# A four-layer graph network on one core: layer-norm sums accumulated while the rows are written, variances on ScalarE, and the relation turned by a relay through DRAM

## What was changed

The two-pass variance replaces bn_stats. VectorE's operation that writes the residual sum now also accumulates the sum of each row (where one operation wrote both halves, two do). GpSimd makes the negative mean from it (`center`), ScalarE squares the centred row into a buffer that is free and accumulates the variance (`squares`), and GpSimd goes on as before. The relation gets a relay of its own from the second turn on: a VectorE block transpose, one DMA out and four back into SQ, from which ScalarE takes the squares. The TensorE product of layer 1 no longer waits for these sums after the first turn. All engines and the DMA queue have new orders of steps, also in the first turns, with other numbers of filler matmuls (`hold_clock`), and four turns are written out ahead of the loop instead of five.

```diff
+        SQUARE_SHARE = (D ** -0.5, 0.5 * D ** -0.5)
+        LAYER_EPS = (EPS, 0.25 * EPS, 4 * EPS)
...
-                once(sp, h[b]["yo_ready"], g)
+                once(sp, h[b]["mean3"], g)
...
+            def rel_out(g, b):
+                sp.wait_ge(f[b]["rel_masked"], 2 * g + 1)
+                spread(rel_kept[b], SQ[b], f[b]["rel_moved"])
+            def rel_regroup(g, b):
+                sp.wait_ge(f[b]["rel_moved"], MOVES * (g - 1) + SPREAD)
+                fetch(SQ[b], rel_kept[b], f[b]["rel_moved"])
...
             def l1_out(g, b):
-                pe.wait_ge(s["norm_ready"], 2 * g + 2)
+                first(pe, g, s["norm_ready"], 2)
...
-            turn_wa(); l0_s2_rows(0, 0); turn_matrix("adjT"); l0_s2_rows(0, 1); turn_matrix("gqk")
-            turn_matrix("wv"); hold_clock(pF[1], 16); l0_turn(0, 0); l0_turn(0, 1); l0_attend(0, 0); turn_matrix("u3"); turn_matrix("w4")
-            l0_attend(0, 1); l0_project(0, 0); l0_project(0, 1); hold_clock_after("adjT", pA[0], 24); x1_to_T(0, 0); l0_s2_rows(1, 0); turn_flags()
-            l1_y(0, 0); hold_clock(pA[0], 10); l1_v(0, 0); turn_matrix("w34"); l0_s2_rows(1, 1); l1_relation(0, 0); x1_to_T(0, 1)
-            turn_matrix("w5"); l1_turn_rel(0, 0); l1_y(0, 1); l1_out(0, 0); turn_matrix("u5"); l1_v(0, 1)
-            l0_attend(1, 0); l1_relation(0, 1); l0_project(1, 0)
+            turn_wa(); turn_matrix("adjT"); l0_s2_rows(0, 0); turn_matrix("gqk"); l0_s2_rows(0, 1)
+            turn_matrix("wv"); hold_clock(pF[1], 40); l0_turn(0, 0); turn_matrix("u3"); hold_clock(pF[1], 3); l0_turn(0, 1); l0_attend(0, 0); l0_attend(0, 1)
+            l0_project(0, 0); l0_project(0, 1); hold_clock(pF[1], 44); x1_to_T(0, 0); turn_matrix("w4"); l0_s2_rows(1, 0); turn_flags()
+            hold_clock_after("adjT", pA[0], 4); l1_y(0, 0); hold_clock(pA[0], 10); l1_v(0, 0); l0_s2_rows(1, 1); x1_to_T(0, 1); hold_clock(pA[0], 5); l1_relation(0, 0); turn_matrix("w34")
+            turn_matrix("w5"); l1_y(0, 1); l1_turn_rel(0, 0); turn_matrix("u5"); l1_v(0, 1); l1_out(0, 0)
+            l1_relation(0, 1)
...
+            def square_sums(o, src, small, sums, which, ready):
+                for k in range(NT):
+                    last = act.activation(o[:, k, :], src[:, k, :], ACT.Square, bias=small[:, 2, k:k + 1],
+                                          scale=SQUARE_SHARE[which],
+                                          accum_out=sums[:, k, 1:2])
+                last.then_inc(ready, 1)
+            def squares(g, b, layer):
+                s = f[b]
+                if layer == 0:
+                    act.wait_ge(s["rstd0"], 4 * g + 1)
+                    once(act, s["y_ready"], 2 * g - 1)
+                    square_sums(X1[b], Y0[b], ln0[b], mv0[b], 0, s["mean0"])
+                elif layer == 1:
+                    act.wait_ge(s["rstd_ready"], 8 * g + 1)
+                    square_sums(X2[b], Y[b], ln[b], mv[b], 0, s["mean_ready"])
+                else:
+                    act.wait_ge(s["rstd_ready"], 8 * g + 5)
+                    square_sums(XB[b], Y[b], ln[b], mv[b], 1, s["mean_ready"])
+            def squares3(g, b):
+                act.wait_ge(h[b]["rstd3"], 4 * g + 1)
+                square_sums(XR[b], YO[b], ln3[b], mv3[b], 0, h[b]["mean3"])
...
             def l1_norm(g, b):
                 s = f[b]
-                act.wait_ge(s["front_psum"], in_bank(g, "relT"))
+                if isinstance(g, int) and g == 0:
+                    act.wait_ge(s["front_psum"], in_bank(g, "relT"))
+                    turned = pF[b][:, :].rearrange("p (i n) -> p i n", i=NT)
+                else:
+                    act.wait_ge(s["rel_moved"], MOVES * g)
+                    turned = SQ[b]
                 for i in range(NT):
-                    act.activation(SQ[b][:, i, :], pF[b][:, i * N:i * N + N], ACT.Square,
+                    act.activation(SQ[b][:, i, :], turned[:, i, :], ACT.Square,
...
-            def statistics(rows_of, count, sums, means, n, done):
-                for k in range(count):
-                    dve.bn_stats(sums[:, k, :], rows_of[:, k, :]).then_inc(done, 1)
-                dve.wait_ge(done, 2 * count * n + count)
-                dve.memset(scratch[:, 0:1], 0.0)
-                for k in range(count):
-                    dve.bn_aggr(means[:, k, :], sums[:, k, :]).then_inc(done, 1)
...
-                dve.scalar_tensor_tensor(flat(Y0[b]), flat(E[b]), -1.0, flat(X0[b]), ALU.add,
-                                         ALU.add).then_inc(s["y0_ready"], 1)
+                for k in range(NT):
+                    last = dve.scalar_tensor_tensor(Y0[b][:, k, :], E[b][:, k, :], -1.0, X0[b][:, k, :], ALU.add,
+                                                    ALU.add, accum_out=mv0[b][:, k, 0:1])
+                last.then_inc(s["y0_ready"], 1)
...
+            def rel_blocks(g, b):
+                s = f[b]
+                dve.wait_ge(s["rel_masked"], 2 * g)
+                dve.wait_ge(s["part_hi"], parted(g, "xT1"))
+                dve.transpose(blocks_by_target(SQ[b]), blocks(rel[b])).then_inc(s["rel_masked"], 1)
...
-                                                    dinv[:, k:k + 1], XB[b][:, k, :], ALU.mult, ALU.add)
+                                                    dinv[:, k:k + 1], XB[b][:, k, :], ALU.mult, ALU.add,
+                                                    accum_out=mv[b][:, k, 0:1])
...
-                    dve.tensor_tensor(flat(YO[b]), flat(YO[b]), flat(XR[b]), ALU.add).then_inc(h[b]["yo_ready"], 1)
-                    return
-                dve.wait_ge(h[b]["state_psum"], in_state(g, 2, "hN"))
-                once(dve, h[b]["out_moved"], OUT_MOVES * g)
-                dve.tensor_tensor(flat(YO[b]), pA[b][:, :], flat(XR[b]), ALU.add).then_inc(h[b]["yo_ready"], 1)
+                    rows = YO[b]
+                else:
+                    dve.wait_ge(h[b]["state_psum"], in_state(g, 2, "hN"))
+                    once(dve, h[b]["out_moved"], OUT_MOVES * g)
+                    rows = pA[b][:, :].rearrange("p (k d) -> p k d", k=NT)
+                for k in range(NT):
+                    last = dve.scalar_tensor_tensor(YO[b][:, k, :], rows[:, k, :], 1.0, XR[b][:, k, :], ALU.mult,
+                                                    ALU.add, accum_out=mv3[b][:, k, 0:1])
+                last.then_inc(h[b]["yo_ready"], 1)
...
-            def shift_and_scale(small, means, e, factor, ready, done):
-                pool.tensor_tensor(small[:, 2, :], means[:, :, 0], minus_one[:, :], ALU.mult).then_inc(ready, 1)
-                pool.tensor_scalar(small[:, 0, :], means[:, :, 1], e, factor, ALU.add, ALU.mult).then_inc(ready, 1)
+            def minus_mean(small, sums, which, ready):
+                pool.tensor_tensor(small[:, 2:4, :], sums[:, :, 0].unsqueeze(1).broadcast_to([P, 2, NT]),
+                                   parts[:, which, :, :], ALU.mult).then_inc(ready, 1)
+            def shift_and_scale(small, sums, which, ready, done):
+                pool.tensor_tensor(small[:, 0, :], sums[:, :, 1], eps[:, which, :], ALU.add).then_inc(ready, 1)
                 pool.wait_ge(ready, done + 2)
                 pool.tensor_tensor(small[:, 1, :], small[:, 0, :], minus_half[:, :], ALU.pow).then_inc(ready, 1)
                 pool.wait_ge(ready, done + 3)
-                pool.tensor_tensor(small[:, 3, :], small[:, 2, :], small[:, 1, :], ALU.mult).then_inc(ready, 1)
+                pool.tensor_tensor(small[:, 3, :], small[:, 3, :], small[:, 1, :], ALU.mult).then_inc(ready, 1)
+            def center(g, b, layer):
+                if layer == 0:
+                    pool.wait_ge(f[b]["y0_ready"], g + 1)
+                    minus_mean(ln0[b], mv0[b], 0, f[b]["rstd0"])
+                else:
+                    pool.wait_ge(f[b]["y_ready"], 2 * g + layer)
+                    minus_mean(ln[b], mv[b], layer - 1, f[b]["rstd_ready"])
+            def center3(g, b):
+                pool.wait_ge(h[b]["yo_ready"], g + 1)
+                minus_mean(ln3[b], mv3[b], 0, h[b]["rstd3"])
...
-            with pe.Fori(5, G) as i:
+            with pe.Fori(4, G) as i:
```

More of the change, by code:

```diff
@@ L81, in four_layer_gnn_kernel @@
         minus_half = sb("minus_half", [P, NT])
-        minus_one = sb("minus_one", [P, NT])
+        parts = sb("parts", [P, 2, 2, NT])
+        eps = sb("eps", [P, 3, NT])
         slope = sb("slope", [P, NT])
-        scratch = sb("scratch", [P, 1])
         flags = sb("flags", [P, 1])
@@ L210, in in_bank @@
         def in_bank(g, what):
-            return (len(BANK) - 1) * g + BANK.index(what) + 1
+            if isinstance(g, int) and g == 0:
+                return BANK.index(what) + 1
+            kept = [x for x in BANK if x not in ("xT1", "relT")]
+            return len(kept) * g + 2 + kept.index(what) + 1
         def parted(g, what):
@@ L685, in first_turns @@
[L685 to L689, removed]
@@ L992, in l1_rel_hi @@
                 s = f[b]
-                act.wait_ge(s["rel_masked"], g + 1)
```

(156 more changed lines are left out.)

718 lines of the change are left out of this document (301 added, 417 removed).

## The computation

```python
def _layernorm(x): return (x - mean(x)) / sqrt(var(x) + 1e-5)       # over the last axis

# layer 0: attention.  h = x W;  e = leaky_relu(s1_i + s2_j) * adj;  out = elu(softmax(e) h + beta h)
# layer 1: rel = adj.T * (q k^T);  out = (rel / norm(rel, axis=2)) v
# layer 2: out = (D^-1/2 adj D^-1/2) (x W2) + bias
# layer 3: three gated steps:  a = adj h (in and out);  z, r = sigmoid(...);
#          hv = tanh(W5 a + U5 (r h));  h = (1 - z) h + z hv
x = _layernorm(x + L0(x));  x = _layernorm(x + L1(x))
x = _layernorm(x + L2(x));  x = _layernorm(x + L3(x))
```

## Where the time went without the edit

| | |
|---|---|
| time, median of 3 runs | 1262.13 us (1262.03 to 1264.35) |
| profiled execution | 1261.35 us, span 1259.5 us |
| TensorE matmul busy (PE) | 1204.4 us, 96% |
| VectorE (DVE) | 1103.2 us, 88% |
| ScalarE (ACT) | 878.4 us, 70% |
| GpSimd (POOL) | 449.0 us, 36% |
| mean granted TensorE clock | 0.994 |
| DMA queue that the kernel uses | 92.33 MB, 39.3% of 16 engines' span |
| chain that ended last | PE 70%, DVE 16%, ACT 6%, issue 4%, DMA 3% |

### Its profile

One profiled execution on the slowest core, in us unless ns is written; L12 is line 12 of the kernel. 1 busy time (PEld: TensorE's weight loads), 2 busy tenths in 40 slices (PEclk: granted clock), 3 DMA queues, 4 the chain that ended last, 5 costly groups with the idle time before them and its releaser, 6 DMA issues.

```text
span 1259.5 us, 29245 instructions
## 1 busy us (share of the span) xinstructions
PE 1204.4 (96%) x10043; PEld 1186.4 (94%) x10043; DVE 1103.2 (88%) x2589; ACT 878.4 (70%) x1997; POOL 449.0 (36%) x714
## 2 busy tenths in 40 slices
PE   5889999999999999999999999999999999999986
PEld 4779999999999999999999999999999999999985
DVE  6888899988989999998999999999998999987765
ACT  4667767776776777777676777777677777776654
POOL 1333334233344334334443433343433334332311
PEclk9999999999999999999999999999999999999998
DMA  4213442425443434535343453534444253443230
GB/s 150 51 35 52 84 77 51 84 52 102 79 91 58 91 58 85 92 66 100 57 83 60 92 92 57 93 59 88 70 92 84 50 100 58 80 88 51 51 68 27
DMA packets 528261, 93.03 MB, mean 74 GB/s; under 512 B 504400, under 2 KB 523344, under 8 KB 528208
## 3 DMA queue, kind: packets, MB, share of 16 engines
q1 hardware_dynamic: 528208, 92.33, 39.3%
HBM read 44.05 MB, written 39.85 MB: 67 GB/s over the span
## 4 chain that ended last, share of the span: by engine, by line
PE 70%; DVE 16%; ACT 6%; issue 4%; DMA 3%; SPq 1%; POOL 0%; ACTq 0%; DVEq 0%; POOLq 0%
PE relation L443 18%; PE gates L443 14%; PE aggregate L443 12%; PE attention L443 7%; PE gates L632 6%; PE aggregate L661 5%; PE aggregate L668 3%; PE gates L639 3%; PE aggregate L462 2%; DVE hT L1528 2%; DVE E L1371 2%; DVE E L1357 2%; DVE rhs_lo L1329 1%; DMA x_kept<-hv 1%; DVE hv L1523 1%
## 5 line engine op out<-in xcount | busy, mean ns | idle before, releaser
L443 PE MATMUL gates<-aT_hi,w_hi 128*128 128x256 f32 x768 | 218.8, 285 | 3.1 <-DVE aT_lo L1329 2.9
L443 PE MATMUL gates<-aT_lo,w_hi 128*128 128x256 f32 x768 | 214.6, 279 | 0.0
L443 PE MATMUL gates<-aT_hi,w_lo 128*128 128x256 f32 x768 | 214.3, 279 | 0.0
L1779 POOL TENSOR_TENSOR ln<-mv,minus_one 128x2 f32<-128x2 f32 x128 | 45.3, 354 | 340.5 <-DVE mv L1338 338.0
L443 PEld LDWEIGHTS gates<-aT_hi,w_hi 128*128 128x128 f32 x768 | 144.5, 188 | 4.4 <-issue 3.0
L443 PEld LDWEIGHTS gates<-aT_lo,w_hi 128*128 128x128 f32 x768 | 144.5, 188 | 0.0
L443 PEld LDWEIGHTS gates<-aT_hi,w_lo 128*128 128x128 f32 x768 | 144.3, 188 | 0.0
L1039 ACT ACTIVATE tr<-gates,br 128x256 f32<-128x256 f32 x192 | 80.3, 472 | 43.9 <-PE gates L443 43.9
L1055 ACT ACTIVATE hv<-aggregate,bh 128x256 f32<-128x256 f32 x192 | 80.5, 474 | 41.1 <-PE aggregate L668 40.7
L443 PE MATMUL aggregate<-aT_hi,w_hi 128*128 128x256 f32 x384 | 107.7, 280 | 0.0
L443 PE MATMUL aggregate<-aT_lo,w_hi 128*128 128x256 f32 x384 | 107.3, 279 | 0.0
(11 more groups left out here) (210 smaller groups left out, 4582.6 us busy)
## 6 DMA issues: line engine op xcount, KB each, us to landing
X<-in_x_dram SPq DMA_DIRECT2D x32, 256.0 KB, 2.9
XR<-XH SPq DMA_DIRECT2D x32, 256.0 KB, 3.1
out_dram<-YO SPq DMA_DIRECT2D x32, 256.0 KB, 3.4
p_kept<-E SPq DMA_DIRECT2D x30, 256.0 KB, 3.3
E<-p_kept SPq DMA_DIRECT2D x120, 64.0 KB, 2.4
x_kept<-SQ SPq DMA_DIRECT2D x30, 256.0 KB, 3.2
rel<-x_kept SPq DMA_DIRECT2D x120, 64.0 KB, 2.4
x_kept<-hv SPq DMA_DIRECT2D x30, 256.0 KB, 3.3
```

The lines of the kernel that those rows point to most:

```text
L443: mm = pe.matmul(o, l, r, start=start and j == 0, stop=stop and j == len(terms) - 1, skip_group_check=True)
L1779: pool.tensor_tensor(small[:, 2, :], means[:, :, 0], minus_one[:, :], ALU.mult).then_inc(ready, 1)
```

## Timing with the edit

The kernel now needs 1.0% more time.

The change makes the kernel slower: 1277.10 us (median of 3 runs, 1273.62 to 1277.11) against 1262.13 us, a ratio of 1.0104 with a 95% interval of 1.0073 to 1.0134 (the ratio goes by all runs, not by the two medians). The profiled execution took 1273.62 us, its span is 1271.7 us; what follows explains the 12.2 us between the two profiled spans, while the medians are 15.0 us apart.

A forecast was written before the change was run, and what follows sets the result against it. TensorE was taken to bound the kernel: 1262.1 us, less 18.0 us for the relation's transposes, plus 2 us for longer layer norm chains in the first turns and at the end, gave 1246 us, range 1237 to 1256.

The forecast's parts named there:

- Only work taken from TensorE, or a wait newly given to it, can move the end: Steady part, 500 to 700 us: TensorE bounds the kernel, its matmuls busy for 197.84 of 200 us.
- Neither [VectorE nor ScalarE] reaches TensorE: Steady part: ScalarE goes from 73% to about 86% busy, VectorE from 91% to about 84%, both below TensorE.
- the pipeline hides the rest: Layer norms: each chain about 0.5 us longer, hidden by the pipeline except in the first turns and the very end.
- The gain from the relation's transposes: TensorE, 30 graphs with four transposes each: 120 x 0.15 us taken away, 18.0 us gained.
- VectorE was to lose about 80 us: VectorE: bn_stats, bn_aggr and memsets go; block transposes, accumulator reads and split operations come; about 80 us less.
- ScalarE was to gain 151 us or more: ScalarE: 256 squares with accumulator reads, 0.382 + 0.207 us each, add 151 us or more.
- The first turns and the end: First turns and very end: the layer norms' longer chains are not hidden and cost 1 to 2 us.
- The way to the other side: Each of 16 turns: late ScalarE high parts and queued DMAs add 1.5 us wait, about 1268 us; slower by over 0.2%: 0.08.

## Review

### Why the prediction was wrong

The prediction was 1246 us, faster, with a range of 1237 to 1256; the kernel took 1277.10 us, slower by 1.0%. A turn is one pass of the loop, two graphs; its length is taken over nine turns of the profile.

The main cause: in the loop's new order VectorE begins two operations with two SBUF sources (E<-X,wa and hT<-keep,hv) while GpSimd runs one of its 512-column steps (XB<-X,bias_r and xs_lo<-X,xs_hi). They are held until GpSimd's step is over, 1.1 us longer than otherwise, once a turn each, and TensorE stands still behind them, 0.84 us for the new state hT and 0.71 us for the low part hs_lo. With those two GpSimd steps cut to 8 columns in the looped turns and nothing else touched, the changed kernel took 1247.95 us; with GpSimd's work whole and two steps of VectorE's loop moved, so that operations that read PSUM run during it, 1254.89 us. Some of the bn_stats, bn_aggr and memsets that the change removes ran beside these GpSimd steps in the kernel before and were not held there (bn_stats 0.41 to 0.43 us); whether leaving some of them in place would have kept the turn short is not shown by any run.

"Only work taken from TensorE, or a wait newly given to it, can move the end" held, and it was a wait: TensorE's busy share from 500 to 700 us was 98.9% and is 97.2%.

"Neither [VectorE nor ScalarE] reaches TensorE" is the step that failed, with the conclusion that the pipeline hides the rest. The shares were forecast about right (VectorE 84%, measured 87% from 500 to 700 us; ScalarE 86%, measured 82%). But a busy share doesn't tell whether a result is there when it is wanted. The new orders were treated as free. They put holds of 1.1 us on wanted results or ahead of them, and TensorE's waits went from 0.74 to 2.14 us a turn. The signs were there in the kernel before: its hT<-keep,hv has a median of 0.69 us and a maximum of 1.69 us.

The gain from the relation's transposes was mis-sized. It was taken as 18.0 us, from 0.15 us a transpose. Four transposes in the stream of TensorE's matmuls, kernel before, in order of time:

```profile
509.84 0.28 PE L443 MATMUL gates<-aT_hi,w_lo 128*128 128x256 f32 x1
509.95 0.60 PE L462 MATMUL relation<-ident,rel 128*128 128x128 f32 x4
510.31 0.36 PE L443 MATMUL aggregate<-adjT_hi,hN_hi 128*128 128x256 f32 x1
510.51 0.28 PE L443 MATMUL aggregate<-adjT_hi,hN_lo 128*128 128x256 f32 x1
```

From 509.84 to 510.51 are 0.67 us. Matmuls that follow each other start 0.117 us apart, so without the transposes it would be 0.23 us: four cost 0.44 us, 0.11 us each, and the 120 cost 13 us. The 0.15 us counted the overlap with the matmuls beside them as theirs. With the two GpSimd steps cut to 8 columns in both kernels, the one with the change has a turn of 72.90 us and the one without it 73.73 us, a difference of 0.83 us. That is near the 0.88 us of a turn's eight transposes. The two GpSimd steps cost the changed kernel 2.18 us a turn and the kernel before 0.55 us, a difference of 1.63 us, and -0.83 + 1.63 gives the 0.80 us by which the changed kernel's turn is longer (75.08 against 74.28 us).

VectorE was to lose about 80 us and lost 51 us. The bn_stats and bn_aggr went as counted; in the trace of the kernel after, the groups that pay are E<-X,wa, whose mean is 0.56 us where it was 0.43, and rhs_lo, 0.77 where it was 0.71. Both are held in every turn or nearly so; a step of 128x2, nmx<-nmx, is held as well (0.55 us in the mean, 0.21 before). Together these three add about 34 us; others, as keep<-tz,hT with 5 us, give some of it back. The groups of instructions of VectorE, whole span, kernel after:

```profile
L1359 DVE TENSOR_TENSOR rhs_lo<-rh,rhs_hi 128x512 fp32r<-128x512 f32 x96 | 74.1, 771 | 8.5 <-ACT rhs_hi L873 8.1
...
L1369 DVE CUSTOM_DVE_ANT_0 E<-X,wa 128x256 f32<-128x256 f32 x128 | 64.0, 556 | 0.7 <-DMA X<-in_x_dram 0.7
...
L1467 DVE STREAM_TRANSPOSE SQ<-rel 128x512 f32<-128x512 f32 x30 | 21.3, 710 | 0.9
...
L1386 DVE TENSOR_SCALAR nmx<-nmx 128x2 f32<-128x2 f32 x32 | 17.5, 546 | 1.1
```

ScalarE was to gain 151 us or more and gained 133 us. A square with its accumulator read was priced at 0.382 + 0.207 us. The rows after show 0.50 and 0.19 us, but the read overlaps the next square: in the timeline squares of a pair begin 0.49 us apart, and 256 x 0.5 us is 128 us of the 133. Groups of ScalarE, whole span, kernel after:

```profile
L959 ACT ACTIVATE X<-Y,ln 128x256 f32<-128x256 f32 x128 | 63.6, 499 | 5.6 <-POOL ln L1779 5.6
...
L1028 ACT ACTIVATE SQ<-SQ 128x256 f32<-128x256 f32 x60 | 24.3, 409 | 1.7 <-DMA SQ<-rel_kept 1.7
...
L959 ACT ACTIVATION_READ_ACCUMULATOR X<-Y,ln 128x1 f32 x128 | 24.2, 189 | 0.0
```

The first turns and the end were to cost 1 to 2 us and cost 1.9 us: 3.3 lost, 1.4 gained.

The way to the other side was named: ScalarE hands its results over late and the relation's DMAs queue ahead of the others, 1.5 us more wait a turn and 1268 us. The size came out close, 1.40 us more a turn, but by luck, as the engine was mostly another: it is VectorE, held by GpSimd. The time came out higher still, in part because the transposes gave back about 13 us and not 18. With the squares cut to 16 columns the changed kernel took 1266.18 us, 0.55 us less a turn, so ScalarE has a part. The DMAs of the relation's relay were not taken out by themselves; with all of them in place the kernel comes to 1247.95 us when the two GpSimd steps are short, which leaves them little.

The orders of the change were not compared with others beyond the moves of these few steps. Why the kernel before bears its own hold on hT at 0.55 us a turn stays open; TensorE has no wait for hT there from 300 to 1100 us.

### What to carry to other kernels

In a kernel where TensorE is 97 to 99% busy and the orders are fixed, a change that adds nothing to TensorE can still lose more than it saves, if it moves a wanted VectorE result behind an operation that GpSimd holds. Look for operations whose maximum is far above their median, and see what GpSimd runs at that time. During GpSimd's long steps let VectorE do what reads PSUM, or what else was seen to keep its length there (bn_stats, block transposes); moving a held step one place is not enough when a wanted one stands behind it.

### What the runs showed of the hardware

A VectorE operation with two SBUF sources that begins while GpSimd runs a 512-column step ends only after that step is over: E<-X,wa takes 1.53 us where it is 0.42, hT 1.76 us where it is 0.69, each once in each of the 11 turns from 300 to 1100 us. So does nmx<-nmx, a tensor_scalar of 128x2 with one SBUF source: 1.17 us where it is 0.17, ten times.

Others with one SBUF source are not held. In the kernel before 44 bn_stats of 128x256 that began during GpSimd's xs_lo or XB took 0.41 to 0.43 us, and ten reciprocals of 128x2 during yT_lo 0.16 us. In the kernel after 21 of the 32x32 block transposes, SQ<-rel, began during GpSimd's hN_lo and took 0.71 us, as elsewhere. Those with one source in PSUM are not held either (0.69 us for xT_lo and hN_lo inside GpSimd's steps).

VectorE operations that are already running when GpSimd's step begins keep their length; GpSimd's step can then be the longer one (XB 1.29 to 1.73 us). The same was seen ten times in the kernel before where rh<-tr,hT began 3 to 9 ns behind GpSimd's hN_lo: it took its usual 0.68 us, and hN_lo about 1.84 us against 1.3 us in the kernel after.
